# Cross-attention in one transformer block: score maxima of head size 8 computed in row groups of 32, and chunks of 512 keys and a rest for head size 32

### Which function is being tuned?

```python
# layer 0, D = 8 (biases bcq, bck, bcv, bp)
qc = _heads(x @ Wcq + bcq)              # 16 x 16 x 256 x 8
kc = _heads(cross_input @ Wck + bck)    # 16 x 16 x 1601 x 8
vc = _heads(cross_input @ Wcv + bcv)
attc = jnp.einsum('bhqd,bhkd->bhqk', qc, kc) * scale
y = y + jnp.einsum('bhqk,bhkd->bhqd', jax.nn.softmax(attc, axis=-1), vc)
...
# layer 1, D = 32 (y is the normalised context)
q = jnp.einsum('bsc,hcd->bhsd', xn, wq)
k = jnp.einsum('btc,hcd->bhtd', yn, wk)
v = jnp.einsum('btc,hcd->bhtd', yn, wv)
a = jax.nn.softmax(jnp.einsum('bhsd,bhtd->bhst', q, k) * D ** (-0.5), axis=-1)
o = jnp.einsum('bhst,bhtd->bhsd', a, v)
```

### What was edited?

Head size 8 (`c0`). The rows of `QS` and `KS` are ordered by head and not by product: head `hh` of the group has rows `32*hh` to `32*hh + 32`, of which 8 to 31 hold its three products. Rows 0 and 1 hold the maxima (ones in `KS`), and the other rows are zero. A chunk of 512 keys of one head is now a matmul over that head's 32 rows, instead of over 96; the last 66 keys of the four heads use all 128 rows, and `score` uses 128 rows instead of 98. Rows 0 and 1 of `QS` are set to zero for each batch by one DMA from a DRAM tensor of zeros, and `KS` is filled by 12 DMAs of 8 rows each instead of 3 of 32. The next batch's queries and keys are projected in step 0 of a batch instead of in step 1, and their DMAs go with it.

Head size 32 (`c1`). The maxima are computed over three chunks of 512 keys and a rest of 66 (the four heads' rests share a bank), as in `c0`, instead of four chunks of 402: 26 jobs a step instead of 32, with 6 of them taken ahead instead of 8.

```diff
     products = ((0, 0), (1, 0), (0, 1))
-    MAX_AT = 96
+    MAX_AT = 0 if small else 96
+    ROWS = P if small else 98
...
+    max_jobs = [(qt, (hh,), c) for c in range(3) for qt in range(QT) for hh in range(HG)]
+    max_jobs += [(qt, tuple(range(HG)), 3) for qt in range(QT)]
...
+    EARLY, MAX_SLOTS = 6, 10
...
-    if small:
-        max_jobs = [(qt, (hh,), c) for c in range(3) for qt in range(QT) for hh in range(HG)]
-        max_jobs += [(qt, tuple(range(HG)), 3) for qt in range(QT)]
-    else:
-        max_jobs = [(qt, (hh,), c) for c in range(4) for qt in range(QT) for hh in range(HG)]
-
-    MW = -(-S // 4) + -(-S // 4) % 2
-    max_cols = [(chunks[c][0], BANK) if c < 3 else (S - REST, REST) for c in range(4)] if small else \
-        [(min(c * MW, S - MW), MW) for c in range(4)]
-    NM = len(max_jobs)
-
-
-    EARLY, MAX_SLOTS = 6 if small else 8, 10
...
-        Q_AT, KEYS_AT, VALUES_AT, UNIT_STEPS, VALUE_STEPS = 2, (0, 4), (0, 4), (1,), (2,)
+        Q_AT, KEYS_AT, VALUES_AT, UNIT_STEPS, VALUE_STEPS = 2, (0, 4), (0, 4), (0,), (2,)
...
-                    for i, pair in enumerate(products):
-                        sp.dma_start(KS[32 * i:32 * i + 32, slot, :, :].bitcast(F32),
-                                     k_parts[slot].rearrange("(g p) j n -> j p g n", g=NG)[pair[1]]
-                                     ).then_inc(k_stacked[0][slot], 16)
-                        for hh in range(HG):
-                            first = 32 * i + D * hh
+                    sp.dma_start(QS[0:2, slot, :, :, :].bitcast(F32).rearrange("a g h n -> a (g h) n"), zero_rows[:, :, :]
+                                 ).then_inc(q_stacked[slot], 16)
+                    for hh in range(HG):
+                        for i, pair in enumerate(products):
+                            first = 32 * hh + D * (i + 1)
+                            sp.dma_start(KS[first:first + D, slot, :, :].bitcast(F32),
+                                         k_parts[slot].rearrange("(g h d) j n -> h j d g n", g=NG, h=HG)[hh, pair[1]]
+                                         ).then_inc(k_stacked[0][slot], 16)
                             sp.dma_start(QS[first:first + D, slot, :, hh, :].bitcast(F32),
...
-                        a, n = max_cols[c]
+                        a, n = (chunks[c][0], BANK) if c < 3 else (S - REST, REST)
                         for j, hh in enumerate(heads):
+                            rows = slice(0, MAX_AT) if not small else slice(32 * hh, 32 * hh + 32) if len(heads) == 1 else slice(0, P)
                             ins = mm(psA[:, slot, j * n:j * n + n],
-                                     QS[0:MAX_AT, slot_q, g if small else 0, hh, qt * P:qt * P + P],
-                                     KS[0:MAX_AT, slot_k, g if small else hh, a:a + n], start=True, stop=True)
+                                     QS[rows, slot_q, g if small else 0, hh, qt * P:qt * P + P],
+                                     KS[rows, slot_k, g if small else hh, a:a + n], start=True, stop=True)
```

More of the change, by code:

```diff
@@ L1129, in cross_attention @@
         k_parts = nc.dram_tensor(f"{name}_k_parts", [2, P, 2, S], F32, kind="Internal").ap() if small else None
+        zero_rows = nc.dram_tensor(f"{name}_zero_rows", [2, H, T], F32, kind="Internal").ap() if small else None
         psA = ps("psA", [P, SLOTS, BANK])
@@ L1143, in cross_attention @@
         written = sem("parts_written")
+        zeros_written = sem("zero_rows_written") if small else None
         q_stacked = [sem("q_stacked0"), sem("q_stacked1")]
@@ L1161, in cross_attention @@
             n_load = 7 + 2 * HG
-            n_first, n_clear = 7, 8
-            K_DMAS, Q_DMAS = len(products), HG * len(products)
+            n_first, n_clear = 8, 9
+            K_DMAS, Q_DMAS = HG * len(products), HG * len(products) + 1
         else:
@@ L1288, in step @@
                             if small:
-                                stack_batch(at.u, at.made, unit_jobs + jobs, NG * KT * at.b + KT)
+                                stack_batch(at.u, at.made, unit_jobs + jobs, NG * KT * at.b + 1)
                             else:
@@ L1307, in _ @@
                     load_kv(1, 1)
+                    sp.dma_start(zero_rows[:, :, :], QS[0:2, 0, :, :, :].bitcast(F32).rearrange("a g h n -> a (g h) n")
+                                 ).then_inc(zeros_written, 16)
+                    sp.wait_ge(zeros_written, 16)
                 for u in range(AHEAD):
@@ L1613, in score @@
                         for h0 in range(0, HG, 2):
-                            ins = mm(out[:, h0:h0 + 2, :], KS[0:MAX_AT + 2, slot_k, k % NG, a:a + n],
-                                     QS[0:MAX_AT + 2, slot_q, k % NG, h0:h0 + 2, :], start=True, stop=True)
+                            ins = mm(out[:, h0:h0 + 2, :], KS[0:ROWS, slot_k, k % NG, a:a + n],
+                                     QS[0:ROWS, slot_q, k % NG, h0:h0 + 2, :], start=True, stop=True)
                     else:
                         for hh in range(HG):
-                            ins = mm(out[:, hh, :], KS[0:MAX_AT + 2, slot_k, hh, a:a + n],
-                                     QS[0:MAX_AT + 2, slot_q, 0, hh, :], start=True, stop=True)
+                            ins = mm(out[:, hh, :], KS[0:ROWS, slot_k, hh, a:a + n],
+                                     QS[0:ROWS, slot_q, 0, hh, :], start=True, stop=True)
                     ins.then_inc(scored, 1)
@@ L1769, in _ @@
                 if small:
-                    clear.link(nc.vector.memset(KS[MAX_AT:P, :, :, :].bitcast(F32), 1.0))
+                    clear.link(nc.vector.memset(KS[:, :, :, :].bitcast(F32), 0.0))
+                    clear.link(nc.vector.memset(KS[0:2, :, :, :].bitcast(F32), 1.0))
                     clear.link(nc.vector.memset(QS[:, :, :, :, :].bitcast(F32), 0.0))
@@ L1810, in take_maxima @@
                         job = ring.take()
-                        n = max_cols[c][1]
+                        n = BANK if c < 3 else REST
                         dve.wait_ge(full[job[0]], filled(job))
```

### What does the profiler show before the change?

The page is one execution under the profiler, slowest core; times in us unless marked ns, Lnnn a source line. Parts: engine busy times, 40 slices in busy tenths (PEclk is TensorE's granted clock), DMA queues, the critical chain, the costliest instruction groups (busy, mean ns, idle before and its releaser), DMA issues. The chain is left out here.

```text
span 6020.5 us, 116856 instructions
## 1 busy us (share of the span) xinstructions
PE 4861.6 (81%) x39915; PEld 3075.0 (51%) x39915; DVE 3911.8 (65%) x8597; ACT 2703.9 (45%) x3488; POOL 1901.5 (32%) x1318
## 2 busy tenths in 40 slices
PE   5986999999999954169985599999999999997432
PEld 3653555555555543146653366655656666555212
DVE  5765877787877735656654566666666666663458
ACT  2442555555555522135442255555545555554220
POOL 1220000000000022224541266665656666564000
PEclk9996999999999966579987699999999999998765
DMA  1112121212121102177730333333433343331000
GB/s 59 59 41 69 41 70 36 70 36 70 36 70 36 33 4 54 34 161 164 164 84 1 80 100 100 99 97 97 104 95 98 99 101 101 99 98 34 4 0 14
DMA packets 318127, 423.19 MB, mean 70 GB/s; under 512 B 95110, under 2 KB 196363, under 8 KB 315531
## 3 DMA queue, kind: packets, MB, share of 16 engines
q1 hardware_dynamic: 316298, 409.38, 27.8%
q10 hardware_dynamic: 1280, 6.56, 0.4%
HBM read 160.55 MB, written 97.80 MB: 43 GB/s over the span
## 5 line engine op out<-in xcount | busy, mean ns | idle before, releaser
L1814 DVE TENSOR_REDUCE c_maxima<-c_psA 128x1 f32<-128x402 f32 (+2 forms) x3712 | 2101.8, 613 | 741.7 <-PE c_psA L1588 701.0
L1453 ACT ACTIVATE YT<-c_psS 128x1024 f32<-128x1024 f32 (+1 forms) x1664 | 1634.2, 1022 | 1335.7 <-PE c_psS L1618 682.7
L1588 PE MATMUL c_psA<-c_KS,c_QS 96*128 96x402 f32 (+2 forms) x4096 | 1274.1, 392 | 135.6 <-DVE c_KP L1791 57.3
L1369 POOL TENSOR_TENSOR c_sums<-c_sums,YT 128x1024 f32<-128x1024 f32 x448 | 1063.2, 2373 | 95.8 <-POOL c_sums L1369 76.3
L1588 PEld LDWEIGHTS c_psA<-c_KS,c_QS 96*128 96x128 f32 x4096 | 690.4, 191 | 606.1 <-issue 271.4
L1631 PE MATMUL c_psO<-YT,XO 128*32 128x256 f32 (+1 forms) x9984 | 771.5, 389 | 2.2 <-ACT YT L1453 1.8
L1618 PE MATMUL c_psS<-c_QS,c_KS 98*128 98x256 f32 (+1 forms) x3328 | 500.9, 288 | 13.8 <-issue 12.2
L1614 PE MATMUL c_psS<-c_QS,c_KS 98*128 98x512 f32 (+1 forms) x1664 | 495.5, 410 | 8.9 <-issue 8.6
L1618 PEld LDWEIGHTS c_psS<-c_QS,c_KS 98*128 98x128 f32 (+1 forms) x3328 | 446.9, 186 | 77.9 <-issue 61.7
L1631 PEld LDWEIGHTS c_psO<-YT,XO 128*32 128x32 f32 (+1 forms) x9984 | 234.7, 108 | 318.1 <-issue 204.4
L879 DVE TENSOR_REDUCE a_neg_max<-a_psA 128x2 f32<-128x512 f32 (+1 forms) x448 | 283.6, 686 | 114.9 <-PE a_psA L677 113.9
(11 more groups left out here) (288 smaller groups left out, 6082.2 us busy)
## 6 DMA issues: line engine op xcount, KB each, us to landing
c_KS<-c_KP SPq DMA_DIRECT2D x1536, 64.0 KB, 2.0
c_KS<-c_KP SPq DMA_DIRECT2D x768, 72.1 KB, 2.1
c_KS<-c_k_parts SPq DMA_DIRECT2D x48, 800.5 KB, 11.0
c_k_parts<-c_KP SPq DMA_DIRECT2D x16, 1601.0 KB
a_KS<-a_k_parts SPq DMA_DIRECT2D x48, 512.0 KB
a_QS<-a_q_parts SPq DMA_DIRECT2D x48, 512.0 KB
c_QS<-c_q_parts SPq DMA_DIRECT2D x192, 128.0 KB
c_q_parts<-c_QP SPq DMA_DIRECT2D x80, 256.0 KB
```

What stands on the lines that cost most here:

```text
L1369: nc.gpsimd.tensor_tensor(sums[:, :, :], before, E[:, (k * KT + q) % ER, :, :], ALU.add).then_inc(added, 1)
L1453: nc.scalar.activation(E[0:n, (k * KT + kt) % ER, :, :], psS[0:n, (k * KT + kt) % SR, :, :], ACT.Exp, scale=scale).then_inc(exped, 1)
L1588: ins = mm(psA[:, slot, j * n:j * n + n], QS[0:MAX_AT, slot_q, g if small else 0, hh, qt * P:qt * P + P], KS[0:MAX_AT, slot_k, g if small ...
L1814: nc.vector.tensor_reduce(maxima[:, qt, heads[0]:heads[0] + len(heads), c], src, AX.X, ALU.max).then_inc(free[job[0]], 1)
```

### How fast was the old version?

| what | value |
|---|---|
| time, median of 3 runs | 6024.69 us (6023.4 to 6027.13) |
| the profiled execution's own time | 6022.2 us |
| its span | 6020.5 us |
| PE (TensorE matmul) busy | 4861.6 us, 81% |
| DVE (VectorE) busy | 3911.8 us, 65% |
| ACT (ScalarE) busy | 2703.9 us, 45% |
| POOL (GpSimd) busy | 1901.5 us, 32% |

### Did it help?

| | time, median | range | runs |
|---|---|---|---|
| before, timed beside it | 6025.91 us | 6023.4 to 6033.1 | 6 |
| changed kernel | 6057.1 us | 6048.77 to 6070.59 | 6 |

The account below looks back on a forecast made before the run. TensorE was taken to bound both cross-attentions. From 6024.7 us, c0's 140 us (2.2 us a step, times 64) came off, with c1 counted at 0 to 10 us gain but not subtracted: 5885 us, range 5820 to 5965.

Parts of the forecast that it names:

- 140 us for c0's steps: c0: 2.2 us saved a step, times 64, gives 140 us off the time.
- way to the other side: Slower case (0.06), 6060 us: 32-row matmuls don't overlap or three banks separate them; TensorE waits in step 0; c1 loses.
- A pair of maxima matmuls takes 0.30 us in row groups instead of 0.55, TensorE saves 3.0 us a step: c0: neighbouring heads in different row groups overlap, 0.25 us less a pair; 12 pairs save TensorE 3.0 us a step.
- VectorE would hold it back, 2.2 of the 3.0 us reach the end: c0: VectorE's reduction rate and the three-bank ring make TensorE wait at times, leaving 2.2 us a step.
- The extra DMAs land a step sooner and aren't on the path: c0 stacking: the extra DMAs land a step sooner than before and cost no time on the path.
- The crowded step 0 costs VectorE and TensorE some: c0, step 0: projecting there puts VectorE's low parts beside the inversion and spreading of the sums; no separate size.
- c1 gains 0 to 10 us: c1: TensorE gains nothing, VectorE's saving is off the path, less waiting may save 0 to 10 us.
- two sums of 7.3 and 7.4 us for the maxima: c1, TensorE a step: 32 matmuls of 402 columns about 7.3 us; 24 of 512 and 8 short ones 7.4.
- fewer handovers: c1: fewer handovers may save a little waiting, within the 0 to 10 us counted for c1.

Follow-up runs that it names:

- run 8: Not a label of a run: in "Those run 8 instructions between two changes", run is a verb and 8 counts instructions of the key projections over 64 rows.

### Why was the prediction wrong?

Two parts of the kernel were changed: c0, the cross-attention of head size 8 (new row order, row groups, earlier projection), and c1, that of head size 32 (26 jobs instead of 32). In c0 TensorE computes the maxima of the scores in pairs of matmuls between its other work, four steps (0 to 3) make a batch, and DMAs stack each batch's keys and queries into the rows of `KS` and `QS` before its first maxima. The forecast was 5885 us, in a range of 5820 to 5965; the kernel took 6057.1 us against 6025.91 before, and 6044.8 against 6024.2 when measured again. The forecast of 5885 us took off 140 us for c0's steps and nothing for c1. In the traces c0's ordinary steps gave next to nothing (97.2 us a batch instead of 97.8), its start and its other losses took 75 us more, and c1 gave 50 back. **The main cause of the loss is that the new row order for head size 8 splits each batch's key DMAs of 32 rows into DMAs of 8 rows, so that the stacking takes 50 us instead of 19.** In the kernel before, with that split alone, the time went from 6027.3 to 6475.8 us. With the split and the earlier projection that hides most of it, but none of the row groups, it went from 6024.2 to 6115.8 us, 92 us more. Against that the part for head size 32 gained 60 us alone (5966.8 against 6027.3), and the row groups, for whose sake the rows were reordered, gave nothing that shows: with the maxima over all 128 rows again the changed kernel took 6036.1 us.

The forecast's way to the other side had come to 6060 us, close to the measured time. That is luck: it supposed that the 32-row matmuls don't overlap and that c1 loses 0.3 us a step, and neither happened.

- **"A pair of maxima matmuls takes 0.30 us in row groups instead of 0.55, TensorE saves 3.0 us a step"** failed, and with it the 140 us: the pair took 0.43 us. The overlap is there: one 32-row matmul alone and two of them together both hold TensorE 0.42 to 0.43 us (1522.28 to 1522.70 alone, 1538.16 to 1538.59 together). But 512 columns at 2.4 GHz are 0.213 us, and twice that is what a pair costs. Four score matmuls that follow a pair hold TensorE 1.14 us instead of 0.93. Per step the maxima gained 1.65 us and the scores, the weighing and the rows of maxima lost 1.53. That the scores lose by the change of shape, and not by their 128 rows instead of 98, was shown: with the maxima over all 128 rows the scores went from 7.50 back to 6.37 us a step. That the 0.21 us within the pair come from the change too is an inference, as no run has several 32-row pairs in a row at 2.4 GHz. The Trainium skill, TensorEngine Tiling (Array Packing), section Key Properties, says: "Changing tiling mode (not just tile) drains the TensorE". The trace agrees for the scores, with about 0.2 us a run of four; the weighing matmuls, of another shape again, lost only 0.13 us a step beside 32-row maxima (7.23 against 7.10). The 0.30 us were taken from key projections over 64 rows, four of which take 1.13 us where one over 128 rows takes 0.70. Those run 8 instructions between two changes and these maxima only 2, which would hide such a cost there; this is argued and not shown.
- **"VectorE would hold it back, 2.2 of the 3.0 us reach the end"** had nothing to act on: VectorE stayed at 77% busy and waited more for TensorE than before (125.8 us against 95.3 in 800 us of c0).
- **"The extra DMAs land a step sooner and aren't on the path"** is the second step that failed, and the costliest in us lost. It failed at the start of c0, where nothing can be ahead: from the first key DMA to the first maxima it took 50.2 us instead of 19.1. In the loop the earlier projection hides it, barely: with the projection back in step 1 the changed kernel took 6413.7 us, and even in step 0 some batches wait up to 3.4 us for their keys in its second trace. The busy share of the 16 DMA engines was 0.49 with 8-row DMAs and 0.81 with 32-row ones, and each busy engine moved 7.3 GB/s instead of 11.6. The Trainium skill, DMA: Bandwidth & Descriptors, section "Why a DMA increments its semaphore by 16 and not by 1", says that a DMA takes the largest number of engines, up to 16, that divides the outermost dimension of both its sides, which is 8 of 16 here. The share of one half agrees; the slower packets come on top of it.
- **The second clearing of `KS`** was part of the change and not in the sum: 13.5 us, once.
- **"The crowded step 0 costs VectorE and TensorE some"**, part of what took 3.0 down to 2.2, is not seen: the step that lost the projection got 5.5 us shorter and the one that got it 5.0 longer.
- **The loop's jump back** was in no term. The loop over four batches jumps back twice, in step 1 of a batch. The two jumps cost 6.4 and 6.3 us before and 15.6 and 16.9 after, 20 us more in all; with the projection, and so the DMAs behind it, back in step 1 they cost 6.9 and 6.4. In the kernel before, given only the 8-row DMAs, they cost about 6 each, and given the early projection besides, 17.5 and 16.5, so the row groups have no part in it. The trace points to the loading of code behind the data DMAs: at the first jump the packets of the kind "instruction" came from the first microsecond of TensorE's gap on before, and from 9 us into it after, with the DMA share at 0.63. It isn't fully shown, as no run took the DMAs alone away and left the projection.
- **The low clock in the first step** was in no term either: in the first trace of the changed kernel TensorE stayed at 1.2 GHz for 52 us from its first maxima, in its second trace for 33, near the kernel before (30). The first step took 38.9 and 34.6 us from the first score, and 30.3 in the one trace with the maxima over all 128 rows, against 25.5 before; 5 of the difference is the projection moved into it. Why the executions differ stays open.
- **"c1 gains 0 to 10 us"** was mis-sized: it gained 50 us in the changed kernel, and with this part alone the kernel took 5966.8 us against 6027.3. My two sums of 7.3 and 7.4 us for the maxima were right for matmuls that don't wait. But in the loop the maxima held TensorE 9.85 us before and 9.15 after, so 2.5 us a step was waiting and slower starts, and the new split took 0.8 of it. It lies in the last key tiles, where VectorE also handles the row of maxima: maxima worth 2.5 us without waiting held TensorE 3.53 us there before and 2.60 after. The forecast had named "fewer handovers" and given them at most 10 us, though in 1700 us of c1 VectorE sat idle 392.7 us before its reductions, 383.1 of them waiting for TensorE's maxima. That the number of handovers is what counted is argued: 6 jobs were taken ahead instead of 8 in the same change, and no run parts the two.

### What carries over to other kernels?

Two 32-row matmuls in row groups between matmuls over 128 rows gained 0.12 us and cost the scores behind them 0.2; before rows are grouped, count how many matmuls of one shape follow each other. Before rows are reordered for the array, look at what the order does to the DMAs that fill them; here pieces of 8 rows instead of 32 cut the rate from 150 to 57 GB/s, and a start that nothing overlaps shows it in full. When two engines pass banks through a ring of three, look at the handovers at the crowded end of the step, not only at the columns: 26 jobs instead of 32, with 6 instead of 8 taken ahead, were worth 50 to 58 us where the columns were nearly the same (12816 against 12864).

### What did the runs show of the hardware that I had not expected?

- Four 128-row score matmuls after a pair of 32-row maxima held TensorE 1.14 us, and after 128-row maxima 0.94. The pair itself held it 0.43 us, as did one 32-row matmul alone, where 512 columns at 2.4 GHz are 0.213.
- A VectorE memset of 12808 columns takes 10.73 us over 2, 32 or 128 rows.
- When a batch's keys were late by 3 to 5 us, the granted clock was 0.50 for 3 to 14 us around the wait, so that a short wait cost more than itself.
- The same program's clock rose 52 us after its first maxima in one execution and 33 in another.
- Eight-row DMAs kept half of the DMA engines busy (share 0.49 to 0.52) though 24 of them were queued: 12 of 200 KB and 12 of 32 KB took 48 to 51 us, 3 of 800 KB and the same 12 of 32 KB took 19. A key packet of 6404 bytes took 840 ns instead of 521.
- At a jump of the loop TensorE stood idle 3.9 us without data DMAs in flight and 13.3 us with them, and the packets marked "instruction" came 0.5 and 9 us into the gap.
